# Weights and sum of each attention layer in one block, with shared buffers

## The edit

Weights and sum of a layer become one block. `edge_soft` takes a function `sum_parts` that builds an object (`SumHeads`, `SumEdges`, which hold what `sum_heads` and `sum_edges` were), and at the end of each engine's weights it calls that engine's part of the sum. No barrier stands between. The sum gets new semaphores in the same stage, banks 0 to 3 of the one PSUM tensor for its sums and banks 4 to 7 for its numbers, scales and projections; the turning of the weights moves to banks 4 to 7, too.

The sum's buffers lie where the weights' are dead: in `gat` one-hots, zeros and two of now four feature buffers in `work`, one in `highs` and one in `held`; the words in `small`. In `edge` and `loops` logits, `work` and `acc` share one `room`. `SP` loads the first features when the look-up is done, the next when all rows read ahead are stored, the rest and the words after the subtraction.

`ahead.ready` goes: DVE waits for the first round of the ring directly. In `edge`, SP waits for the end of the look-ups (`picked`) before it stores its share of `pre`. In `loops` the reload moves to the start of `loops_join`, ahead of the bias.

```diff
 def edge_soft(... work, small, ..., sum_parts, ...):
     with Stage(nc, g, f"{name}_weights") as st:
-        work = st.sb("work", [128, 2 * RUN])
+        gate_rows, end_rows, carry, rest = small_parts(small)
...
+        sums = sum_parts(st, banks)
             @block.sync
+                sp.wait_ge(picked, UNITS_ALL)
+                sums.highs_free(sp)
                 ahead.keep(sp, by_act, ALL_AHEAD)
                 if own_rows is not None:
-                    sp.wait_ge(picked, UNITS_ALL)
                     sp.wait_ge(mixed, 1)
                     own_rows.load_first(sp)
                 ahead.all_kept(sp)
+                sums.held_free(sp)
+                if mean is None:
+                    sp.wait_ge(before_exp, PIECES)
+                else:
+                    sp.wait_ge(divided, 1)
+                sums.on_sync(sp)
             @block.gpsimd
                 for i in range(RING):
                     gather_first(pool, g, table, ring, i)
+                sums.on_gpsimd(pool)
...
+                sums.on_vector(v)
...
+                if mean is None:
+                    pe.wait_ge(w_put, len(turns))
+                sums.on_tensor(pe)
 class SumHeads:
-    HELD, LAST, PLACES = 3, RUN - LOOPS * EDGE_COLS, RUNS // STRIPES
+    HELD, LEAD = 4, 5
+    def highs_free(self, sp):
+        if self.edge is not None:
+            self.load_feats(sp, 0)
+    def held_free(self, sp):
+        if self.edge is not None:
+            self.load_feats(sp, 1)
+    def on_sync(self, sp):
+        sp.dma_start(self.quad_words, ...).then_inc(self.words_in, 16)
+        if self.edge is not None:
+            for n in range(2, self.HELD):
+                self.load_feats(sp, n)
+        for n in range(S // QUAD):
+            if self.edge is not None and n % self.spaced(n) == 0 and self.step_at(n) >= self.HELD:
+                self.load_feats(sp, self.step_at(n))
+            ahead.load(sp, self.ring, (n + self.LEAD) * QUAD, self.summed, self.loaded, self.load_known)
-                if reload is not None:
-                    for t in range(0, T, GRP):
-                        in_two(sp, reload[:, t:t + GRP, :], ...)
-                    sp.wait_ge(back_in, 32 * (T // GRP))
 gat_loops, loops_join:
+                    for t in range(0, T, GRP):
+                        in_two(sp, feat[:, t:t + GRP, :], by_tile[:, t:t + GRP, :], back_in)
                     sp.dma_start(bias[:], spread(A["L3_gnn_bias"])).then_inc(b_in, 16)
...
                     v.wait_ge(b_in, 16)
+                    v.wait_ge(back_in, 32 * (T // GRP))
 class Ahead:
-    def ready(self, eng, loaded, ring):
     def wait_for_rows(self, eng, loaded, ring, s, j):
-        if k in self.plan.places:
-            eng.wait_ge(loaded[...], s * 16 // RING + 16 * (1 + j // RING))
+        if k in self.plan.places and s + j >= RING:
+            eng.wait_ge(loaded[...], 16 * ((s + j) // RING))
         else:
             wait_for_rows(eng, ring.rows_in, ring.before, s, j)
```

More of the change, by code:

```diff
@@ L1369, in _ @@
                     act.activation(part, part, ACT.Exp).then_inc(exps, 1)
+                if mean is not None:
+                    act.wait_ge(divided, 1)
+                sums.on_scalar(act)
             @block.vector
@@ new lines, in __init__ @@
+    def __init__(self, nc, g, st, ring, weight, acc, ahead, banks, hot, zeros, quad_words, edge=None):
+        self.nc, self.g, self.ring, self.weight, self.acc, self.ahead, self.hot, self.zeros, self.quad_words = nc, g, ring, weight, acc, ahead, hot, zeros, quad_words
+        self.WH = weight.shape[2]
+        self.part, self.numbers = banks[:, 0:SETS, :], banks[:, SETS, :]
+        self.IN_PSUM = 512 // self.WH
+        self.scales = banks[:, SETS + 1, :].rearrange("p (c w) -> p c w", w=self.WH)
+        self.own = [banks[:, SETS + 2 + b, :] for b in range(2)]
+        self.loaded = st.sems("loaded", len(ahead.plan.places))
+        self.place_known, self.load_known, self.words_in, self.scales_in = (st.sem(n) for n in ("place_known", "load_known", "words_in", "scales_in"))
+        self.sum_hot, self.msg_ready, self.summed, self.empty, self.copied, self.cleared = (
+            st.sem(n) for n in ("sum_hot", "msg_ready", "summed", "empty", "copied", "cleared"))
+        self.edge = edge
+        if edge is not None:
+            feats_t, self.result, self.kept_in, self.ef = edge
+            self.ef_in = st.sems("ef_in", self.HELD)
+            self.projected, self.own_put, self.own_out = st.sem("projected"), st.sem("own_put"), st.sem("own_out")
+            self.ef_v = feats_t.rearrange("(k p) e -> p k e", p=128)
@@ new lines, in on_tensor, with project, quad @@
+    def on_tensor(self, pe):
+        g, rows = self.g, self.ring.rows
+        def project(n):
+            b, place, lo, cols = self.step_of(n)
+            low = (RUNS - 1 - place) * H
+            pe.wait_ge(self.ef_in[n % self.HELD], 16 * STRIPES * (n // self.HELD + 1))
+            if n % self.PARTS == 0 and b >= 2:
+                pe.wait_ge(self.own_put, b - 1)
+            for k in range(KD):
+                for m in range(STRIPES):
+                    mm = pe.matmul(self.own[b % 2][m * 32:(m + 1) * 32, lo:lo + cols], g.edge_proj[:, k, low:low + 32], self.ef[n % self.HELD][:, m, k, 0:cols],
+                                   start=(place == 0 and k == 0), stop=(place == self.PLACES - 1 and k == KD - 1))
+            mm.then_inc(self.projected, 1)
+        def quad(s, j):
+            words = load_quad(self.nc, self.quad_words, s, j)
+            pe.wait_ge(self.sum_hot, s + (j + QUAD))
+            pe.wait_ge(self.msg_ready, 2 * chunks_by(s, j + QUAD - 1))
+            multiply_quad(self.nc, pe, words, self.hot, self.part, rows, D + self.WH, j, self.cleared, self.summed)
+            n = (s + j) // QUAD
+            if self.edge is not None and (n + 1) % self.spaced(n) == 0:
+                project(self.step_at(n))
+        pe.sem_inc(self.summed, HOTS)
+        pe.wait_ge(self.words_in, 16)
+        for_quads(quad)
@@ L2193, in edge_gat @@
         table = st0.dram("table", (N, D))
-        mean = st0.sb("mean", [EP, C])
-        ring = Ring(nc, g, st0, "ring", D + 1)
-        ahead = Ahead(g, st0, "edge", table, EDGE_PLAN)
+        room = st0.sb("room", [128, 3 * RUN])
+        logit, work = room[:, 0:RUN], room[:, RUN:]
+        acc = room[0:P, 0:T * (D + 1)].rearrange("p (t d) -> p t d", t=T)
+        zeros = room[0:P, T * (D + 1):(T + 1) * (D + 1)]
         own_rows = OwnRows(st0, "own", A["edge_attr_quads"])
         with Stage(nc, g, "edge_soft") as st1:
+            mean = st1.sb("mean", [EP, C])
+            ring = Ring(nc, g, st1, "ring", D + 1)
+            ahead = Ahead(g, st1, "edge", table, EDGE_PLAN)
             proj = st1.sb("proj", [128, KD, 2 * H])
@@ L3471, in all_kept @@
             eng.wait_ge(self.kept[k], self.kept_before[k] + 16 * len(self.plan.chunks[k::self.HELD]))
-    def ready(self, eng, loaded, ring):
-        for m, k in enumerate(self.plan.places):
-            eng.wait_ge(ring.rows_in[k], ring.before[k] + 16 * QUAD)
-            eng.sem_inc(loaded[m], 16)
     def load(self, eng, ring, c, summed, loaded, known):
```

358 lines of the change are left out of this document (156 added, 202 removed).

## The program it belongs to

```python
# gat (loops is alike, with an edge from every node to itself added)
feat = (h @ W_gat).reshape(N, 8, 32)
e = leaky_relu(el[src] + er[dst], 0.2)
e = exp(e - segment_max(e, dst)[dst])
out = segment_sum(feat[src] * (e / segment_sum(e, dst)[dst])[:, :, None], dst)
# edge
msg = (node_feats[src] + edge_feats) @ W1.T + b1
s = msg @ W4.T + b4 + (node_feats @ W5.T + b5)[dst]
w = exp(s - segment_max(s, dst)[dst]); w = w / segment_sum(w, dst)[dst]
agg = segment_sum(w.mean(-1)[:, None] * msg, dst)
```

## Baseline

| what | value |
|---|---|
| median of 3 runs (lowest, highest) | 4890.51 us (4889.34, 4898.49) |
| profiled execution: time, span | 4885.7 us, 4883.9 us |
| mean granted clock of TensorE | 0.86 |
| busy share of PE, DVE, ACT, POOL | 72%, 59%, 18%, 35% |
| DVE idle ahead of the sum in gat, edge, loops | 43.3, 51.1, 35.6 us |
| sum block, first to last instruction, gat | 460.0 to 750.7 us |
| the same, edge | 1450.8 to 1725.7 us |
| the same, loops | 4279.8 to 4541.9 us |

### Its profile

The page is one execution under the profiler, slowest core; times in us unless marked ns, Lnnn a source line. Parts: engine busy times, 40 slices in busy tenths (PEclk is TensorE's granted clock), DMA queues, the critical chain, the costliest instruction groups (busy, mean ns, idle before and its releaser), DMA issues. The chain is left out here.

```text
span 4883.9 us, 61951 instructions
## 1 busy us (share of the span) xinstructions
PE 3527.9 (72%) x17086; PEld 2567.2 (53%) x17100; DVE 2863.1 (59%) x6555; ACT 898.6 (18%) x1879; POOL 1714.9 (35%) x1596
## 2 busy tenths in 40 slices
PE   3782884949418677856679898989959859287179
PEld 2551553545215445623357676767759745265157
DVE  6895766359859875678731313121162279686748
ACT  0000001310000012215712213131314310000022
POOL 4676750567768500010020000000006557767000
PEclk9896995959759997978889898999969979699679
DMA  3784993448759900002475252535332268456010
GB/s 98 198 228 150 363 345 114 121 141 222 218 159 368 353 10 20 0 31 119 177 227 181 93 192 95 192 108 175 118 104 69 76 178 235 139 180 190 13 37 21
DMA packets 458992, 739.81 MB, mean 151 GB/s; under 512 B 71336, under 2 KB 329526, under 8 KB 454277
## 3 DMA queue, kind: packets, MB, share of 16 engines
q1 hardware_dynamic: 303619, 491.17, 30.0%
q0 software_dynamic: 88064, 183.54, 14.5%
q10 hardware_dynamic: 67066, 62.09, 3.8%
HBM read 593.94 MB, written 142.31 MB: 151 GB/s over the span
## 5 line engine op out<-in xcount | busy, mean ns | idle before, releaser
L905 PE MATMUL gin_up_sums<-gin_ring,gin_high 125*128 125x504 f32 (+1 forms) x1400 | 532.0, 380 | 31.8 <-PEq L183 31.8
L905 PE MATMUL gin_up_sums<-gin_ring,gin_low 125*128 125x504 f32 (+1 forms) x1400 | 523.0, 374 | 0.0
L885 DVE BATCH_NORM_STATS2 gin_up_stat<-gin_mlp_z 128x6 f32<-128x500 f32 (+1 forms) x112 | 70.1, 626 | 584.3 <-ACT gin_mlp_z L959 584.3
L2692 POOL IOTA two_route_pid<- 125x1 f32 x1 | 0.1, 133 | 1067.3 <-POOLq L183 1067.3
L905 PEld LDWEIGHTS gin_up_sums<-gin_ring,gin_high 125*128 125x128 f32 x1400 | 267.5, 191 | 73.5 <-issue 36.8
L3381 PE MATMUL edge_sum_part<-edge_ring_rows,edge_sum_hot 128*125 x832 | 209.1, 396 | 116.9 <-DVE edge_sum_hot L2161 116.8
L3753 PE MATMUL adj_counts_part<-adj_counts_far,adj_counts_low 128*128 128x325 bf16 x1032 | 217.5, 344 | 103.5 <-DVE adj_counts_far L3729 49.7
L905 PEld LDWEIGHTS gin_up_sums<-gin_ring,gin_low 125*128 125x128 f32 x1400 | 267.9, 191 | 40.2 <-issue 3.7
L3381 PE MATMUL loops_sum_part<-loops_ring_rows,loops_sum_hot 128*125 x832 | 211.0, 412 | 86.9 <-DVE loops_ring_rows L1666 86.0
L3381 PE MATMUL gat_sum_part<-gat_ring_rows,gat_sum_hot 128*125 x832 | 200.6, 395 | 62.5 <-DVE gat_ring_rows L1666 49.9
L3381 PEld LDWEIGHTS edge_sum_part<-edge_ring_rows,edge_sum_hot 128*125 128x125 f32 x832 | 150.5, 190 | 175.2 <-issue 154.6
(11 more groups left out here) (863 smaller groups left out, 8083.4 us busy)
## 6 DMA issues: line engine op xcount, KB each, us to landing
gin_ring<-gin_adj SPq DMA_DIRECT2D x80, 1260.0 KB, 5.7
gin_ring<-gin_adj SPq DMA_DIRECT2D x60, 945.0 KB, 4.8
edge_own_rows<-edge_attr_quads_in SPq DMA_DIRECT2D x97, 512.0 KB, 12.4
gin_adj<-adj_counts_tile SPq DMA_DIRECT2D x25, 1575.0 KB
gat_sum_ef<-edge_attr_t_in SPq DMA_DIRECT2D x128, 256.0 KB
edge_ring_rows<-pre SPq DMA_DIRECT2D x51, 512.0 KB, 13.1
pre<-gat_gat_held ACTq DMA_DIRECT2D x144, 128.0 KB
gat_ring_rows<-pre SPq DMA_DIRECT2D x36, 512.0 KB, 9.9
```

The costliest lines, as they stand in the source:

```text
L885: v.bn_stats(stat[:, f, p * 6:(p + 1) * 6], z1[:, f, t0 * P:(t0 + n) * P]).then_inc(stats, 1)
L905: mm = pe.matmul(sums[h][k][:, 0:n * PC].rearrange("p (t n) -> p t n", n=PC), piece[:, t, k * 128:(k + 1) * 128], counts, start=(t == 0 an ...
L2692: pool.iota(pid[:], pattern=[[0, 1]], base=0, channel_multiplier=1, allow_small_or_imprecise_dtypes=True).then_inc(made, 1)
```

## On the chip

Faster: a run takes 1.8% less time than it did.

The changed kernel takes 4804.4 us (median of 4 runs) beside 4889.9 for the kernel before on the same chip: ratio 0.9824, interval 0.9806 to 0.9841, 85.6 us less. Forecast were 75. The span went from 4883.9 to 4799.0 us.

The account below looks back on a forecast made before the run. Seams where the sum waits for POOL's gathers, then POOL in loops and transfers in gat and edge, were taken to bound the kernel; 39 + 24 + 12 = 75 us saved gave 4815 us against the median 4890.5, range 4785 to 4860.

Parts of the forecast that it names:

- Gat, 39 forecast: Gat layer: sum begins when DVE is done, POOL late next by 3 to 6 us; 39 us saved, bounds 19 and 43.3.
- everything else (PE, transfers) shifts: Gat sum: all but POOL moves earlier by 43.3 us, from 725.3 to 682.
- The fourth buffer: Gat sum: a fourth buffer of edge features adds no bytes per second; costed at nothing, -3 if it smooths waits.
- SP's later stores: Edge: SP's storing of the last 60 rows read ahead waits for the look-ups' end; 19 us of cover, cost nothing.
- Edge, 24 forecast: Edge layer: quad 16 27 us ahead, 16 left if POOL repeats its mean; 24 us taken.
- The 2.40 beside adds: Edge: beside the running sum a POOL gather takes 2.09 + 0.31 = 2.40 us, one per DVE round.
- the pace of the transfers: Edge sum from quad 16 on: 2.73 us a quad, set by the transfers.
- Loops, 12 forecast: Loops: POOL's gap gives 20.5 us, less 8.5 for a new stall in the join; net 12 us.
- under cover of the sum: Loops: the own rows' reload, ten transfers, 3.2 MB, was issued in 12.46 us hidden behind the sum before the change.
- (c): Rival, all sums: start no earlier, something still waits for the 64th gather; only restarts go, 17 us, 4874; chance 0.06.
- (d): Rival, edge: gathers stay at 2.40 us throughout, sum 76 us later, kernel slower at 4916; chance 0.06.
- (b): Rival, all sums: POOL sets every end; gat 19.1, edge about 1, loops 12; 32 us, 4858; chance 0.18.

Follow-up runs that it names:

- e9: Changed kernel, but behind each GpSimd gather of the three sums it clears an unused tile of 64 columns; 4820.7 us.
- e6: Changed kernel with an unused 32-byte tile, so three of gat's four feature buffers begin 32 bytes past a multiple of 64; 4806.7 us.
- e2: Changed kernel with three buffers of edge features in gat in place of four; 4807.0 us.
- e3: Changed kernel, but in loops SP reloads the own rows inside the sum, behind its last ring load, into a longer room; 4799.2 us.
- e1: Changed kernel, but VectorE begins each layer's sum only when the last of the 64 first gathers has landed, without a barrier; 4863.1 us.
- e5: Kernel before with an unused 32-byte tile ahead of two of gat's three feature buffers, so they begin at a multiple of 64 bytes; 4875.9 us.
- e4: Changed kernel, but the edge sum's VectorE add takes a constant from PSUM in place of own rows from SBUF; 4792.0 us.
- e8: Changed kernel with 12 places for rows read ahead in gat and loops in place of 8; 4763.1 us.
- e7: Changed kernel, but edge's own rows, ring and rows read ahead begin at multiples of 64 bytes, tiles in another order; 4802.3 us.

## Afterwards

### Why the prediction was right

The mechanism held in each layer, and the sum (85 for 75) was inside the range of the forecast.

- *Gat, 39 forecast, 42.8 measured.* GpSimd was named as late next, and is, and e9 shows that it sets the pace throughout; the end was worked out from its gathers, so "everything else (PE, transfers) shifts" did no harm. From VectorE's last weight to GpSimd's last gather it was to be 263.1 and is 262.1, and the tail from last scaling to last copy 25.4 and is 25.0. The term that was mis-sized is the one between, from that gather to the end of the last scaling: 711.5 - 25.4 - 680 = 6.1 forecast, and it is 4.0. With the features 32 bytes off, much as they lay before, gat wins 336.8 - 297.8 = 39.0 (e6). So the place of the buffers in the merged layout, for which the forecast had no term, is the nearest reason for the other 3.8, though they are little more than the repeat of this layer.
- *The fourth buffer, nothing*: right (e2). *SP's later stores, nothing*: right; the last pick starts at 1225.4 and the first store leaves at 1245.16, the 19 us of cover that the forecast counted.
- *Edge, 24 forecast, 27.7 measured.* The forecast had quad 16 27 us ahead and took 3 of them off for a GpSimd that might fall behind. Quad 16 is 28 ahead and nothing is lost behind it: the 3 are the term that was mis-sized. The last first gather was to end 61 us after VectorE's weights; it ends 56.2 after (1410.98 - 1354.83). The 2.40 beside adds was right, the mean behind it a little too high. The pace from there, forecast as 2.73 us a quad, is 219.3/81 = 2.71. The step that failed is to call it "the pace of the transfers": at 385 GB/s nothing is won, since GpSimd's gathers beside the adds allow no more.
- *Loops, 12 forecast, 14.8 measured.* GpSimd's first gather of the sum comes 35.5 us after the last exponential and came 56.0 after it: 20.5, to the tenth. The stall in the join was worked out as 9.8 and taken as 8.5; it is 9.7. That the 9.8 fits is luck: it had 12.5 for the issue of the ten transfers and 3.9 for the bias, and the issue takes 6.6 and the bias 10.1. The step that failed is "under cover of the sum": the reload at the end did cost the loops sum about 4 us, as e3 shows by putting it back, and these 4 are the rest of the 24.5.
- *Rivals.* (c) would have been 17 us; e1, which is that rival made real, wins in gat 18.3 less the 11.0 of the address (e5), in edge 6.4, in loops 11.6 less the join's 9.7: about 16. It fell because waits for rows are by quad. (d) needed gathers at 2.40 throughout; they are at 0.95 whenever VectorE waits, and e4 shows that the two SBUF operands of the add are what slows them (2.10 beside it, at most 0.96 with one operand in PSUM). The Trainium skill ("SBUF — State Buffer", section "SBUF: two separate sides") has a VectorE operation with two SBUF inputs shut out a GpSimd operation only where that reads SBUF; that it slows the issue of gathers is what this case's rows show. (b) named the right engine for gat and loops, and one of two for edge, but priced it by a distance from GpSimd's end to the sum's end that was slack: in gat 749.9 - 706.3 = 43.6 before and 704.7 - 675.6 = 29.1 now.

### What to carry to other kernels

A barrier between two stages cost here what its slowest engine still had to do, and when it went, the engine that was waited for became the pace: look at once for what else waits for it (here an in-order queue whose next work stood behind 144 stores: about 23 of the 41 us that e8 won). Where taking away a limit wins nothing, look for a second one at the same pace before calling the first no limit (edge, e4 and e7). When a change moves buffers, compare the rate of the transfers at equal DMA share before believing in the order of work. A load that is "hidden" at the end of a stage isn't, if it runs beside the last data that the stage waits for (3.9 us in e3).

### What was not expected of the hardware

The start address of a transfer's place in a partition. Feature loads are packets of 1 KB; gat's steady rate was 387 GB/s with none of the buffers off a multiple of 256 bytes (e5), 378 with one of four (changed), 363 with two of three (before), 361 with three of four (e6). Before and e5 differ in nothing but the tile of 32 bytes, and so do changed and e6. The four rates lie on a line of 36 GB/s times the share of buffers that are off. The Trainium skill ("DMA: Bandwidth & Descriptors", section "How a descriptor splits into AXI transactions") says that a descriptor that doesn't start on 256 bytes begins with a transaction from the boundary below, whose first bytes are fetched for nothing. It tells this of bytes that are read; here the place that is written was moved, and the rates go the same way. An offset of 128 bytes was only seen as one buffer of four, and not tried by itself.

A GpSimd instruction of 0.166 us behind each gather lengthened the cycle in gat and loops by only 0.039: the gap of 0.30 between gathers, given as issue, has room for other work of that engine.
